# One attention layer on one core: the loop over pairs of batches is unrolled per batch, queries and keys are copied in order from two banks, and values pass through DRAM

## The chip, the core and the metric

The kernel runs on 1 core of one Trainium2 chip. The metric is device time in microseconds (us) of one launch. The engines are called PE (matmul), DVE (vector), ACT (scalar), POOL (GpSimd) and SP (which here issues DMA alone); PEld is PE's loading of weights. Each engine works through its own list of instructions in order, and semaphores tie the lists together.

## What is computed

The input is x of 16 batches (b), 250 rows and 128 features. Five layers follow each other: a causal filter that leaves L = 123 rows per batch, a linear attention with a small MLP, a mixture of 8 experts in which each expert picks rows, a softmax attention, and a mixture of 8 experts with one expert per row. Only the softmax attention and the layers at its two ends are touched:

```python
qkv = x @ w_qkv                                   # x: normalised rows, 16 x 123 x 128
q, k, v = jnp.split(qkv, 3, axis=-1)              # each 16 x 123 x 512
q = q.reshape(b, HEADS, n, HEAD_DIM)              # 8 heads of 64, a raw reshape of each batch
k = k.reshape(b, HEADS, n, HEAD_DIM)
v = v.reshape(b, HEADS, n, HEAD_DIM)
scores = jnp.einsum('bhnd,bhmd->bhnm', q, k) * jnp.exp(temperature)
scores = jnp.where(jnp.eye(n, dtype=bool), mask_value, scores)
attn = jax.nn.softmax(scores, axis=-1)
out = jnp.einsum('bhnm,bhmd->bhnd', attn, v)
out = out.reshape(b, n, HEADS * HEAD_DIM)
return out @ w_out + b_out
```

The reshape has no transpose in it: with row t and chunk j (j = 0..7, 64 columns each), element number t * 8 + j of a batch's list of 64-vectors goes to head (t * 8 + j) // 123. So a head is 123 consecutive vectors of the list ordered by t, then by j.

## The kernel before

All is in one function, one list of instructions per engine. The PSUM banks are ps0 to ps7 (512 columns each), and one large SBUF tensor, `arena`, holds nearly all other tiles.

The attention goes by pairs of batches, i = 0..7. Pair 0 and pair 7 are written out; pairs 1 to 6 run in a hardware loop on each engine. For a pair, PE does the following.

- `queries_keys(i, p)` and `values(i)` call `fill` (line 539): for 128 output columns and the 246 rows of both batches, three products in the fp32r type are added up, with the weights and the rows split in a high and a low part (`w_hi`, `w_lo`, `z_hi`, `z_lo`). POOL splits the weights (lines 1054, 1056) well ahead; ACT and DVE split the rows (L762, L1343).
- ACT copies the queries (`queries`, L897) and DVE the keys (`keys`, L1350), 64 x 492 at a time, from PSUM to SBUF. They read PSUM in order and write SBUF with a step of 8 elements, which puts the vectors into the order (t, j).
- ACT copies the values in the same way (`values`, L904, four copies per pair). PE then transposes them head by head (`values_across`, by the helper on L335), and ACT copies the result (`values_rows`, L911).
- `scores` (L569, L573): per quad of four heads a bf16 product that puts a large negative number on the diagonal, then four fp32 products. Each fp32 product shows as two instructions in the trace.
- DVE takes the maxima (`maxima`, L1370, L1372), ACT the exponents with their sums (`exponents`, L918), DVE the reciprocals (L1386), POOL multiplies (L1071).
- `weights_across` (PE, L335) transposes the weights; DVE copies three of a pair's four quads back (L1402, L1408) and ACT one (L925).
- `weighted` (L602) multiplies weights and values, DVE copies the output (`output`, L1380), `project` (L608) multiplies by `w_out`, and DVE adds the result and the bias to h (L1419, L1420), which signals `h_l2`.

The order on PE within a pair sets which waits are seen: the last head of `weighted(i, 1)` waits until ACT has made all four copies of the next pair's values, and then come `values_across`, `scores` of the next pair's first batch and two times `project`.

After the last batch: the statistics of the next layer norm, its rows (`norm_[5]`), transposes, the `router` logits (L666), and on DVE the choice of an expert per row (from L1457). SP stores h and the normalised rows to DRAM (L311) when all is done, and the last layer gathers from there. The weights of the last layer (`fw1`, `fw2`, `fb`) are loaded by SP at the start of the attention.

Of the kernel before, what the change touches and what calls it, by code (L numbers as in the profile page):

```python
# [7 lines left out]
NB, LIN, D = 16, 250, 128  # L8
K = 128
L = LIN - K + 1  # L10
# [94 lines left out]
def build(nc, wt_d, xT_d, wa_d, wc_d, wb_d, fw1_d, fw2_d, fb_d, wqkv_d, c_d, out_d):  # L105
    ctx = ExitStack()
    with ctx:
# [8 lines left out]
        w_hi, w_lo = sb("w_hi", [128, NQKV], FR), sb("w_lo", [128, NQKV], FR)  # L116
# [4 lines left out]
        ps = [ctx.enter_context(nc.psum_tensor(f"ps{i}", [128, 512], F32)) for i in range(8)]  # L121
        rows_d = nc.dram_tensor("rows", [T, 2 * D], F32, kind="Internal").ap()

# [41 lines left out]
        wqkv = region(15, NQKV)  # L165
# [9 lines left out]
        vm, es, esT, oP = [], [], [], []  # L175
        qT, kT, vT = [arena[0:DH, o + 2 * CH * n:o + 2 * CH * (n + 1)] for n in range(3)]
        o += 6 * CH
        for _ in range(2):
            for lst, cols, parts in ((vm, F1, L), (es, CH, L), (esT, CH, L), (oP, GL, 128)):
                lst.append(arena[0:parts, o:o + cols])  # L180
                o += cols
        assert o <= 15 * 2048
# [48 lines left out]
        def sems(text):  # L231
# [5 lines left out]
        wa_in, wb_in, cc_in, fw_in, fb_in, wqkv_in, w_split, rows_st = sems(  # L237
            "wa_in wb_in cc_in fw_in fb_in wqkv_in w_split rows_st")
# [18 lines left out]
        qk_mm, vv_mm, q4_ev, k4_ev, v4_ev, vt_tr, vm_ev, sc4_mm, max_s, exp_s = sems(  # L257
            "qk_mm vv_mm q4_ev k4_ev v4_ev vt_tr vm_ev sc4_mm max_s exp_s")
        rec_s, es_n, es_tr, es_evA, es_evD, av_mm, o_ev, pr_mm, h_l2 = sems(
            "rec_s es_n es_tr es_evA es_evD av_mm o_ev pr_mm h_l2")  # L260
# [3 lines left out]
        z_lo_s = sem("z_lo_s")  # L264
# [8 lines left out]
        def qk_banks(i, half):  # L273

            at = 4 + 2 * half if isinstance(i, int) and i == 0 else 4 - 4 * half
            return ps[at:at + 2]

        def v_banks(i):

            return ps[4:6] if isinstance(i, int) and i == 0 else ps[0:2]  # L280

        def out_banks(p):

            return ps[4:6] if p == 0 else ps[2:4]

# [3 lines left out]
        def chunks(t, f):  # L289

            return t.rearrange("p (b t j) -> p j b t", b=2, j=J)[:, 2 * f:2 * f + 2]
# [3 lines left out]
        def _(sp):  # L295
# [9 lines left out]
            sp.dma_start(wqkv, wqkv_d).then_inc(wqkv_in, 16)  # L305

            def by_tokens(dst, src, signal):

                d = dst.rearrange("(b l) c -> l b c", b=NB)
                for lo, hi in ((0, 120), (120, L)):  # L310
                    sp.dma_start(d[lo:hi], src[lo:hi]).then_inc(signal, 16)  # L311


            sp.wait_ge(sc_mm, NB)
            sp.wait_ge(w_split, 2)
            sp.dma_start(fw1, fw1_d).then_inc(fw_in, 16)
            sp.dma_start(fw2, fw2_d).then_inc(fw_in, 16)
            sp.dma_start(fb, fb_d).then_inc(fb_in, 16)
            sp.wait_ge(h_l2, NB)
            by_tokens(rows_d[:, D:], h, rows_st)  # L320
            sp.wait_ge(norm_[5], G)
            by_tokens(rows_d[:, 0:D], z, rows_st)
# [7 lines left out]
        def _(pe):  # L330
# [199 lines left out]
            def z_across_1(g):  # L530
                group_to_features(g, z, norm_[4], ps[g], z_tr[2])

            def fill(bank, i, col0):


                for n in range(2):
                    cols = slice(col0 + n * 128, col0 + (n + 1) * 128)
                    for m, (w, zz) in enumerate(((w_hi, z_hi), (w_hi, z_lo), (w_lo, z_hi))):
                        last = mm(bank[:, n * P2:(n + 1) * P2], w[:, cols], zz[:, bass.ds(i * P2, P2)],  # L539
                                  start=m == 0, stop=m == 2)  # L540
                return last

            def queries_keys(i, p):

                first = isinstance(i, int) and i == 0
                if p == 0 and not first:
                    pe.wait_ge(vm_ev, i * 2)
                for n in range(2):
                    fill(qk_banks(i, p)[n], i, (2 * p + n) * 256).then_inc(qk_mm, 1)

            def values(i):
                before = 2 if isinstance(i, int) and i == 0 else i * 4 + 4
                pe.wait_ge(q4_ev, before)
                pe.wait_ge(k4_ev, before)
                for n in range(2):
                    fill(v_banks(i)[n], i, 2 * J * DH + n * 256).then_inc(vv_mm, 1)

            def values_across(i):

                for p in range(2):  # L560
                    for hh in range(J):
                        last = tr(ps[4 + p][0:L, hh * DH:(hh + 1) * DH], col(vT, p * J + hh))
                    last.then_inc(vt_tr, 1)

            def scores(i, p):

                for q in range(2):
                    bank = ps[2 * p + q]
# [7 lines left out]

            def weights_across(i, p):

                b = i * 2 + p
                if p == 0 and not (isinstance(i, int) and i == 0):  # L580
                    pe.wait_ge(h_l2, b)
                for q in range(2):
# [1014 lines left out]
```

## Time and profile before

| what | value |
| --- | --- |
| median of 3 runs | 531.22 us (528.14 to 537.1) |
| span of the profiled execution | 526.3 us |
| PE busy / PEld busy | 404.7 us (77%) / 329.9 us (63%) |
| DVE / ACT / POOL busy | 281.4 us (53%) / 256.6 us (49%) / 156.6 us (30%) |
| mean granted TensorE clock | 0.847 |
| bytes by DMA | 20.48 MB, mean 39 GB/s |

The profiled execution's own time is shown as its span, from the first to the last instruction; the runs' times lie 1.8 to 10.8 us above it, the median 4.9 us. A granted clock of 1.00 is 2.4 GHz, of 0.50 it is 1.2 GHz. A row of the timeline gives start, length, engine, line, operation, output<-input, count and in brackets the idle time before with what ended it; a row of grouped instructions gives the count, then busy us and the mean ns of one.

### The profile page before, as it was taken

The page shows a single profiled execution, that of the slowest core. Times are in us where ns is not written, and L with a number is a line of the kernel's source. Part 1 is how long each engine was busy: PE and PEld are TensorE (multiplying, and loading weights), DVE is VectorE, ACT ScalarE, POOL GpSimd, SP SyncE. Part 2 cuts the span into 40 slices and gives each one's busy share as a digit, 9 for nine tenths or more (in the row PEclk, how much of TensorE's full clock was granted, in tenths as well). Part 3 has the DMA queues.
Part 4 walks back from the last instruction along what each step waited for, and adds up shares of the span by engine and source line. Part 5 has one row for each costly group of instructions (what it writes and reads, how often), then busy time and mean ns, then how long its engine had stood idle before and what let it go on. Part 6 is the DMA issues. An engine that isn't in the chain of part 4 may idle for free.

```text
span 526.3 us, 7369 instructions
## 1 busy us (share of the span) xinstructions
PE 404.7 (77%) x2369; PEld 329.9 (63%) x2370; DVE 281.4 (53%) x750; ACT 256.6 (49%) x610; POOL 156.6 (30%) x196
## 2 busy tenths in 40 slices
PE   0276996925399987989897979797979772689884
PEld 0166994415365577878786878787878662356653
DVE  6976575492543465636455463636363727244442
ACT  1434525636163259956656565748393450233331
POOL 1337305086160041302011111111020520467763
PEclk9999998975599998687879796969696975699998
DMA  8500000000000029000000000000000060212220
GB/s 339 219 0 1 1 1 2 0 0 0 2 0 0 1 62 431 28 0 1 1 1 0 0 0 0 0 0 0 0 0 1 0 153 2 60 51 70 62 58 9
DMA packets 7707, 20.48 MB, mean 39 GB/s; under 512 B 1078, under 2 KB 5145, under 8 KB 7172
## 3 DMA queue, kind: packets, MB, share of 16 engines
q1 hardware_dynamic: 5844, 16.17, 8.3%
q0 software_dynamic: 1840, 4.03, 2.8%
q8 instruction: 12, 0.20, 0.2%
q14 instruction: 11, 0.09, 0.1%
HBM read 17.17 MB, written 3.52 MB: 39 GB/s over the span
## 4 chain that ended last, share of the span: by engine, by line
PE 48%; DVE 21%; ACT 11%; issue 8%; POOL 7%; DMA 4%; DVEq 0%; POOLq 0%; ACTq 0%
PE ps L335 10%; PE ps L573 9%; PE ps L608 5%; ACT arena L904 5%; PE ps L602 3%; DMA arena<-rows,take 3%; PE ps L539 3%; PE ps L487 2%; PE ps L569 2%; PE ps L510 2%; DVE st L1119 2%; POOL out L1096 2%; DVE arena L1157 2%; ACT arena L768 2%; DVE arena L1402 2%
## 5 line engine op out<-in xcount | busy, mean ns | idle before, releaser
L335 PE MATMUL ps<-cc,arena 64*123 64x64 f32 (+6 forms) x563 | 90.3, 304 | 64.6 <-ACT arena L768 23.1
L335 PEld LDWEIGHTS ps<-cc,arena 64*123 64x123 f32 (+6 forms) x563 | 75.1, 186 | 94.2 <-issue 47.5
L1071 POOL TENSOR_TENSOR arena<-arena,sums 123x492 f32<-123x492 f32 x32 | 32.2, 1006 | 182.5 <-DVE sums L1386 182.5
L918 ACT ACTIVATE arena<-ps,mx,ksc 123x123 f32<-123x123 f32 x128 | 55.9, 449 | 44.1 <-DVE mx L1372 44.1
L573 PE MATMUL ps<-arena 64*123 64x123 f32 x256 | 50.1, 355 | 0.0
L573 PEld LDWEIGHTS ps<-arena 64*123 64x123 f32 x256 | 42.5, 252 | 10.5 <-issue 10.5
L602 PE MATMUL ps<-arena 123*64 123x123 f32 x256 | 32.0, 272 | 21.8 <-ACT arena L904 14.5
L1370 DVE TENSOR_REDUCE mx<-ps 123x4 f32<-123x492 f32 x32 | 21.4, 670 | 43.6 <-PE ps L573 43.6
L602 PEld LDWEIGHTS ps<-arena 123*64 123x64 f32 x256 | 26.6, 136 | 25.9 <-ACT arena L904 16.2
L1380 DVE COPY arena<-ps 64x246 f32<-64x246 f32 x64 | 25.9, 405 | 23.7 <-PE ps L602 23.0
L768 ACT ACTIVATE arena<-arena,shift,rs 123x128 f32<-123x128 f32 x64 | 26.3, 482 | 20.2 <-POOL shift L1016 20.2
L904 ACT ACTIVATE arena<-ps 64x492 f32<-64x492 f32 x32 | 33.8, 1056 | 4.5 <-PE ps L539 4.0
L967 ACT ACTIVATE arena<-ps 128x128 f32<-128x128 f32 x23 | 6.4, 278 | 57.8 <-PE ps L335 57.8
L1350 DVE COPY arena<-ps 64x492 f32<-64x492 f32 x32 | 32.5, 1086 | 2.4 <-issue 1.2
L897 ACT ACTIVATE arena<-ps 64x492 f32<-64x492 f32 x32 | 32.5, 1113 | 1.1 <-PE ps L539 1.0
L1009 POOL TENSOR_SCALAR shift<-mv 123x4 f32<-123x4 f32 x20 | 6.8, 341 | 86.7 <-DVE mv L1122 85.9
L608 PE MATMUL ps<-wb_sb,arena 128*123 128x128 f32 x128 | 31.1, 429 | 0.5 <-DVE arena L1380 0.5
L1086 POOL DMA_INDIRECT arena<-rows,take x23 | 22.7, 989 | 28.2 <-DVE take L1492 21.5
L608 PEld LDWEIGHTS ps<-wb_sb,arena 128*123 128x123 f32 x128 | 29.4, 320 | 2.4 <-issue 1.7
L539 PE MATMUL ps<-z_hi,w_hi 128*128 (+1 forms) x96 | 30.2, 315 | 0.6 <-DVE z_lo L1343 0.6
L1096 POOL DMA_INDIRECT out<-arena,give x23 | 23.1, 1005 | 21.7 <-DVE arena L1516 15.7
L704 PE MATMUL ps<-arena 128*128 x46 | 26.4, 658 | 3.0 <-issue 2.5
(224 smaller groups left out, 865.0 us busy)
## 6 DMA issues: line engine op xcount, KB each, us to landing
arena<-fw SPq DMA_DIRECT2D x2, 2048.0 KB, 10.5
arena<-fb SPq DMA_DIRECT2D x1, 2560.0 KB, 18.7
wb_sb<-wb SPq DMA_DIRECT2D x1, 2392.0 KB, 14.5
arena<-xT SPq DMA_DIRECT2D x4, 500.0 KB, 6.9
rows<-arena SPq DMA_DIRECT2D x2, 960.0 KB
arena<-wc SPq DMA_DIRECT2D x1, 832.0 KB, 8.1
arena<-wqkv SPq DMA_DIRECT2D x1, 768.0 KB, 15.9
wa_sb<-wa SPq DMA_DIRECT2D x1, 709.5 KB, 6.5
```

Of the source, the lines that this page charges most:

```text
L335: return nc.tensor.transpose(out, in_, ident[0:p, 0:p])
L539: last = mm(bank[:, n * P2:(n + 1) * P2], w[:, cols], zz[:, bass.ds(i * P2, P2)], start=m == 0, stop=m == 2)
L573: last = mm(bank[0:L, a * L:(a + 1) * L], col(qT, p * J + hh), col(kT, p * J + hh), start=False, stop=True, skip_group_check=True)
L602: last = mm(out_banks(p)[hh // 4][0:DH, (hh % 4) * L:(hh % 4 + 1) * L], vm[p][:, hh * DH:(hh + 1) * DH], col(esT[p], hh), start=True, stop ...
L608: last = mm(ps[6 + p][0:L, 0:D], oP[p].rearrange("p (t m) -> p m t", m=4)[:, m, :], B("wout")[:, m * D:(m + 1) * D], start=m == 0, stop=m ...
L768: last = fn(dst[:, b, :], src_of(b), ACT.Identity, bias=shift[:, b:b + 1], scale=rs[:, b:b + 1])
L897: fn(chunks(qT, 2 * p + q), bank[0:DH, 0:2 * P2].rearrange("p (j b t) -> p j b t", j=2, b=2), ACT.Copy).then_inc(q4_ev, 1)
L904: fn(vT.rearrange("p (b t j q) -> p j b t q", b=2, j=4, q=2)[:, 2 * n:2 * n + 2, :, :, q], v_banks(i)[n][q * DH:(q + 1) * DH, 0:2 * P2].re ...
L918: last = fn(col(es[p], hh), ps[2 * p + q][0:L, a * L:(a + 1) * L], ACT.Exp, bias=mx[:, p, 1, hh:hh + 1], scale=ksc[0:L, 0:1], accum_out=su ...
L1071: nc.gpsimd.tensor_tensor(half, half, sums[:, p, 1, 4 * q:4 * q + 4, None].to_broadcast([L, 4, L]), ALU.mult).then_inc(es_n, 1)
L1096: nc.gpsimd.indirect_dma_start(out_d, bass.IndirectOffsetOnAxis(ap=give[:, t:t + 1], axis=0), ot[t % 4], None, bounds_check=T - 1, oob_is_ ...
L1350: V.tensor_copy(chunks(kT, 2 * p + q), bank[DH:128, 0:2 * P2].rearrange("p (j b t) -> p j b t", j=2, b=2))\
```

## The change

The attention is written out for all 16 batches, with no loop, and one batch at a time. PE's turn for batch b is: scores of b+1, projection of b-1, transposes of the weights of b, queries and keys of b+2, weighted values of b, values of b+2. Queries and keys come from plain fp32 products, 8 per batch, into banks 0 and 1 (eight blocks of 128 columns); one copy per batch reads both banks across the blocks and writes SBUF in order. Values come from one fp32 product with 512 columns; ACT copies them to `v_tok`, SP stores them to DRAM and loads them back by head. All copies of transposed weights are DVE's. POOL adds the output bias to h ahead of time. Statistics, norm, transposes, router logits and the stores of rows for the last layer start group by group (4 batches) inside the attention, and the weights of the last layer are loaded after values 3, 5 and 7.

```diff
-        w_hi, w_lo = sb("w_hi", [128, NQKV], FR), sb("w_lo", [128, NQKV], FR)
+        w_hi, w_lo = sb("w_hi", [128, 9 * D], FR), sb("w_lo", [128, 9 * D], FR)
+        wqkv = sb("wqkv_sb", [128, NQKV])
+        v_d = nc.dram_tensor("v_rows", [NB, L * F1], F32, kind="Internal").ap()
...
+        def by_position(p0):
+            return psum[p0:p0 + DH, 0:1024].rearrange("p (j t) -> p t j", j=J)[:, 0:L, :]
+        def in_order(t):
+            return t.rearrange("p (t j) -> p t j", j=J)
...
+            def values_by_head(b):
+                p, n = b % 2, 32 * (b // 2 + 1)
+                sp.wait_ge(v4_ev, b + 1)
+                by_tokens(v_d[b].rearrange("(t c) -> t c", t=L), v_tok[p], v_st[p])
+                sp.wait_ge(v_st[p], n)
+                if b >= 2:
+                    sp.wait_ge(av_mm, 2 * (b - 1))
+                by_tokens(vm[p].rearrange("n (h d) -> n h d", h=J), v_d[b].rearrange("(h n d) -> n h d", h=J, n=L), v_ld[p])
...
+            for b in range(NB):
+                if b + 1 < NB:
+                    scores(b + 1)
+                if b:
+                    project(b - 1)
+                weights_across(b)
+                if b + 2 < NB:
+                    queries_keys(b + 2)
+                weighted(b)
+                if b + 2 < NB:
+                    values(b + 2)
+                if b in (1, 3):
+                    z_across_1((b + 3) // 2)
+                if b in (8, 12):
+                    z_across_2((b - 8) // 4)
+                if b in (9, 13):
+                    router((b - 9) // 4)
...
+            for b in range(NB):
+                if b + 1 < NB:
+                    exponents(b + 1)
+                if b + 2 < NB:
+                    queries(b + 2)
+                    values(b + 2)
...
+            for b in range(NB):
+                if b + 1 < NB:
+                    maxima(b + 1, 0)
+                if b:
+                    add_attention(b - 1)
+                if b + 1 < NB:
+                    maxima(b + 1, 1)
+                weights_back(b)
+                if b + 1 < NB:
+                    reciprocals(b + 1, 0)
+                if b + 2 < NB:
+                    keys(b + 2)
+                if b + 1 < NB:
+                    reciprocals(b + 1, 1)
+                output(b)
+                if b in (5, 9, 13):
+                    stats_5((b - 5) // 4)
+                if b in (9, 13):
+                    logits((b - 9) // 4)
```

The three loops are PE's, ACT's and DVE's. Before, this is what stands on PE behind the last copies of a pair's values (loop body; L602 weighted values, L335 transposes of values, L569 and L573 scores, L608 projection):

```order
L602 MATMUL ps<-arena 64x123 [waits es_evA,es_evD]
L602 MATMUL ps<-arena 64x123 x6
L600 REGISTER_ALU
L602 MATMUL ps<-arena 64x123 [waits o_ev,v4_ev]
L335 MATMUL ps<-cc,arena 123x64 x16
L569 MATMUL ps<-negd,identb 123x492
L573 MATMUL ps<-arena 123x123 x4
L569 MATMUL ps<-negd,identb 123x492
L573 MATMUL ps<-arena 123x123 x4
L608 MATMUL ps<-wb_sb,arena 123x128 x4
```

Now a whole turn of PE, for b = 5, is this (L580 and L584 scores, L621 projection, L351 transposes of weights, L561 queries and keys):

```order
L580 MATMUL ps<-negd,identb 123x492 [waits exp_s,k4_ev,q4_ev]
L584 MATMUL ps<-arena 123x123 x4
L580 MATMUL ps<-negd,identb 123x492 [waits exp_s]
L584 MATMUL ps<-arena 123x123 x4
L621 MATMUL ps<-wb_sb,arena 123x128 [waits h_l2,o_ev]
L621 MATMUL ps<-wb_sb,arena 123x128 x3
L351 MATMUL ps<-cc,arena 123x123 [waits o_ev,es_n]
L351 MATMUL ps<-cc,arena 123x123 x3
L351 MATMUL ps<-cc,arena 123x123 [waits o_ev,es_n]
L351 MATMUL ps<-cc,arena 123x123 x3
L561 MATMUL ps<-arena,wqkv_sb 128x123 [waits k4_ev,q4_ev,z_ev2]
L561 MATMUL ps<-arena,wqkv_sb 128x123 x7
```

Behind them the turn ends with the weighted values (L605) and the values of b+2 (L570); v_ld1 is the load from DRAM:

```order
L605 MATMUL ps<-arena 64x123 [waits es_ev,v_ld1]
L605 MATMUL ps<-arena 64x123 x3
L605 MATMUL ps<-arena 64x123 [waits es_ev]
L605 MATMUL ps<-arena 64x123 x3
L570 MATMUL ps<-wqkv_sb,arena 123x512 [waits v4_ev]
```

The transposes of values are gone from PE, the wait for four copies (v4_ev, o_ev) in the middle of the weighted values is gone, and the values are waited for at v_ld, two turns after they are made. On ACT, the stretch behind the exponents was, per pair (L897 queries, L904 values, L911 transposed values):

```order
L897 ACTIVATE arena<-ps 64x2x246 [waits qk_mm]
L924 ISA
L925 ACTIVATE arena<-ps 123x492 [waits es_tr]
L904 ACTIVATE arena<-ps 64x2x246 [waits vv_mm]
L904 ACTIVATE arena<-ps 64x2x246
L902 REGISTER_ALU
L904 ACTIVATE arena<-ps 64x2x246 [waits vv_mm]
L904 ACTIVATE arena<-ps 64x2x246
L939 REGISTER_ALU
L911 ACTIVATE arena<-ps 123x512 [waits vt_tr]
L911 ACTIVATE arena<-ps 123x512
```

Now a turn of ACT is this (L905 exponents, L888 queries, L895 values):

```order
L905 ACTIVATE arena,sums<-ps,mx,ksc 123x123 [waits max_s,es_tr]
L905 ACTIVATE arena,sums<-ps,mx,ksc 123x123 x3
L905 ACTIVATE arena,sums<-ps,mx,ksc 123x123 [waits max_s]
L905 ACTIVATE arena,sums<-ps,mx,ksc 123x123 x3
L888 ACTIVATE arena<-ps 64x984 [waits qk_mm]
L895 ACTIVATE arena<-ps 123x512 [waits v_st1,vv_mm]
```

The queries' copy stands behind both quads of exponents, and PE's next scores wait for it (q4_ev).

## Rows read from the trace of the kernel before

**Rows 1.** The page's head: span of the profiled execution.
```profile
span 526.3 us, 7369 instructions
```
**Rows 2.** Busy time by stretch; last columns: PEclk, DMA share, GB/s.
```profile
194.40:423.04 228.64, 201.81 (x1240) 176.91 (x1240) 122.92 (x289) 146.29 (x370) 40.82 (x52) 0.81 0.07 30
277.54:304.84 27.30, 24.36 (x152) 21.36 (x152) 14.23 (x31) 16.78 (x44) 4.03 (x4) 0.81 0.00 0
...
287.00:297.00 10.00, 10.00 (x42) 8.61 (x41) 3.08 (x8) 4.79 (x18) 0.00 (x0) 0.50 0.00 0
297.50:304.00 6.50, 6.49 (x50) 5.72 (x49) 5.09 (x12) 4.26 (x13) 2.42 (x3) 1.00 0.00 0
```
**Rows 3.** The chain that ended last, in order of time: start, length, what.
```profile
173.01 1.61 PE ps L487 x4
...
250.05 1.91 PE ps L602 x16
...
386.74 1.91 PE ps L602 x16
...
408.91 1.86 ACT arena L918 x8
```
**Rows 4.** Timeline of one pair, PE and ACT.
```profile
281.23 4.30 ACT L904 ACTIVATE arena<-ps 64x492 f32<-64x492 f32 x4 [0.55 <-PE ps L539]
...
285.58 0.42 PE L602 MATMUL ps<-arena 123*64 123x123 f32 x2 [2.08 <-ACT arena L904]
...
288.54 0.67 PE L569 MATMUL ps<-negd,identb 123*123 123x492 bf16 x1
...
293.62 3.86 PE L608 MATMUL ps<-wb_sb,arena 128*123 128x128 f32 x16
...
297.31 0.37 PE L569 MATMUL ps<-negd,identb 123*123 123x492 bf16 x1
...
299.01 1.12 PE L573 MATMUL ps<-arena 64*123 64x123 f32 x8
```
**Rows 5.** Timeline of PE at full clock, outside the loop.
```profile
183.16 3.71 PE L335 MATMUL ps<-cc,arena 128*120 128x128 f32 x32 [0.81 <-DVE arena L1326]
...
415.88 1.91 PE L602 MATMUL ps<-arena 123*64 123x123 f32 x16 [0.76 <-DVE arena L1408]
417.72 2.06 PE L608 MATMUL ps<-wb_sb,arena 128*123 128x128 f32 x8
```
**Rows 6.** Grouped instructions, shapes kept apart, whole span.
```profile
L904 ACT ACTIVATE arena<-ps 64x492 f32<-64x492 f32 x32 | 33.8, 1056 | 4.5 <-PE ps L539 4.0
L1350 DVE COPY arena<-ps 64x492 f32<-64x492 f32 x32 | 32.5, 1086 | 2.4 <-issue 1.2 <-PE ps L539 0.8
L1380 DVE COPY arena<-ps 64x246 f32<-64x246 f32 x64 | 25.9, 405 | 23.7 <-PE ps L602 23.0
L1370 DVE TENSOR_REDUCE mx<-ps 123x4 f32<-123x492 f32 x32 | 21.4, 670 | 43.6 <-PE ps L573 43.6
L1372 DVE TENSOR_SCALAR mx<-mx,ksc 123x4 f32<-123x4 f32 x32 | 7.8, 243 | 1.1
L1408 DVE COPY arena<-ps 123x492 f32<-123x492 f32 x8 | 5.4, 671 | 5.8 <-PE ps L335 5.8
L925 ACT ACTIVATE arena<-ps 123x492 f32<-123x492 f32 x8 | 4.7, 582 | 5.9 <-PE ps L335 5.9
```
**Rows 7.** Timeline at the two ends of the attention.
```profile
194.41 0.64 PE L335 MATMUL ps<-cc,arena 123*128 123x123 f32 x4 [0.56 <-ACT arena L768]
...
422.75 0.29 DVE L1420 TENSOR_TENSOR arena<-arena,wb_sb 123x128 f32<-123x128 f32 x1
423.07 8.17 SPq L311 DMA_DIRECT2D rows<-arena  x4
...
433.57 0.29 DVE L1457 TENSOR_TENSOR sm<-ps,wb_sb 123x128 f32<-123x128 f32 x1 [8.85 <-PE ps L666]
```
**Rows 8.** DMA issues: the gather of 128 rows, median us to landing.
```profile
arena<-rows,take POOLq DMA_INDIRECT x23, 2.9
```

More of the change, by code:

```diff
@@ L543, in queries_keys @@
[L543 to L565, printed above, removed]
+                if g:
+                    pe.wait_ge(h_l1, G)
+                if g > 1:
+                    pe.wait_ge(h_l2, 2 * g - 3)
+                group_to_features(g, z, norm_[4], ps[7 if g else 2], z_tr[2])
@@ L661, in _ @@
-            attention(NB // 2 - 1, False)
-            def router(g):
-                pe.wait_ge(z_ev[3], g + 1)
-                for b in range(BG * g, BG * g + BG):
-                    last = mm(ps[4][0:L, b * NE:(b + 1) * NE], col(zT, b), B("wr"), start=True, stop=True)
-                last.then_inc(lg1_mm, 1)
-            group_to_features(2, z, norm_[5], ps[2], z_tr[3])
-            for g in range(3):
+            scores(0)
+            z_across_1(1)
+            queries_keys(1)
+            values(1)
@@ L913, in exponents, with features_1, features_2, queries @@
-            def exponents(i, p, quads):
-                for q in quads:
-                    act.wait_ge(max_s, (i * 2 + p) * 2 + q + 1)
+            def features_1(g):
+                evacuate(7 if g else 2, zT, z_tr[2], z_ev[2], g)
+            def features_2(g):
+                evacuate(7, zT, z_tr[3], z_ev[3], g)
+            def queries(b):
+                act.wait_ge(qk_mm, b + 1)
+                fn(in_order(qT[b % 2]), by_position(0), ACT.Copy).then_inc(q4_ev, 1)
+            def values(b):
+                act.wait_ge(vv_mm, b + 1)
+                if b >= 2:
+                    act.wait_ge(v_st[b % 2], 32 * (b // 2))
+                fn(v_tok[b % 2], ps[2][0:L, :], ACT.Copy).then_inc(v4_ev, 1)
@@ L921, in exponents @@
                     last.then_inc(exp_s, 1)
-            def weights_across(i):
-                act.wait_ge(es_tr, i * 4 + 3)
-                fn(esT[1][:, 0:4 * L], ps[6][0:L, 0:4 * L], ACT.Copy).then_inc(es_evA, 1)
-            def attention(i, ahead):
-                if not (isinstance(i, int) and i == 0):
-                    exponents(i, 0, (0, 1))
-                exponents(i, 1, (0,))
-                if ahead:
-                    queries(i + 1, 0)
-                exponents(i, 1, (1,))
-                if ahead:
-                    queries(i + 1, 1)
-                weights_across(i)
-                if ahead:
-                    values(i + 1)
-                    act.wait_ge(vt_tr, i * 2 + 4)
-                    values_rows()
@@ new lines, in output, with add_attention @@
+            def output(b):
+                dve.wait_ge(av_mm, 2 * b + 2)
+                if b:
+                    dve.wait_ge(pr_mm, b)
+                two = psum[0:DH, 5 * 512:7 * 512].rearrange("p (q c) -> p q c", q=2)
+                for par in range(2):
+                    last = V.tensor_copy(oP[par * DH:(par + 1) * DH, :].rearrange("p (q c) -> p q c", q=2),
+                                         two[:, :, par:4 * L:2])
+                last.then_inc(o_ev, 1)
+            def add_attention(b):
+                dve.wait_ge(pr_mm, b + 1)
+                dve.wait_ge(h_bias, b // BG + 1)
+                V.tensor_tensor(h[:, b, :], ps[7][0:L, 0:D], h[:, b, :], ALU.add).then_inc(h_l2, 1)
@@ new lines, in _ @@
+            keys(0)
+            maxima(0, 0)
+            maxima(0, 1)
+            keys(1)
+            reciprocals(0, 0)
+            reciprocals(0, 1)
+            for b in range(NB):
+                if b + 1 < NB:
+                    maxima(b + 1, 0)
+                if b:
+                    add_attention(b - 1)
[11 more added lines that the diff above has]
+                    stats_5((b - 5) // 4)
+                if b in (9, 13):
+                    logits((b - 9) // 4)
```

449 lines of the change are left out of this document (175 added, 274 removed).

## The prediction

> **What bounds the kernel now.** I read the busy time by stretch first, then the chain that ended last, then the timeline of one pair, then the groups for the price of each operation. The attention, from the first transposes of its input to the last sum into h, takes 423.04 - 194.41 = 228.6 us of the 526.3 us span [rows 1, 7], and it is the only large stretch that the change touches. In it PE is busy for 201.8 of 228.6 us, ACT for 146, DVE for 123, POOL for 41 [rows 2]: PE is the engine to watch, and the chain agrees, since the weighted values on PE return in it once per pair. Five pairs lie between 250.05 and 386.74 us [rows 3], so a pair takes 27.34 us and a batch 13.67.
>
> A busy PE is not a fast PE here, and the reader should see two leaks in the timeline. First, the last head of a pair's weighted values stands idle for 2.08 us until ACT has made four copies of values, 4.30 us long [rows 4]. Second, the granted clock is 0.50 (1.2 GHz) for ten microseconds soon after that idle time and 1.00 (2.4 GHz) before and after it, while PE is busy all along [rows 2]. What the low clock costs is seen in the scores, which the same rows hold at both levels: 293.62 - 288.54 = 5.08 us low, and 299.01 + 1.12 - 297.31 = 2.82 us high [rows 4].
>
> **One turn of PE after the change, at full clock.** The scores stay: 2.82 us. The projection stays and takes 2.06 us for its 8 instructions at full clock, against 3.86 us for 16 at half [rows 4, 5]; it hardly depends on the clock. Eight transposes of weights, at 3.71 / 32 = 0.116 us each [rows 5], make 0.93. The weighted values stay at 1.91 [rows 5]. Queries and keys are eight fp32 products of 123 columns, two instructions each as in the weighted values; 16 instructions at 1.91 / 16 cost 1.9. The values are one fp32 product of 512 columns: four instructions of 480 columns took 1.61 [rows 3], so two of 512 take 0.86. The sum is 2.82 + 2.06 + 0.93 + 1.91 + 1.9 + 0.86 = 10.5, and six changes from one kind to the next at about 0.1 us make 11.1 us, my estimate. Taken out are the three-part fills and the 16 transposes of values per pair; on PE's own account the turn is not much lighter than before. The gain is that nothing in it should wait, and so that the clock should not fall.
>
> **Does anything wait within those 11.1 us?** The order on DVE puts the second maximum of b+1 behind the sum of b-1, so one loop runs: scores 2.82, projection 2.06, sum 0.29 [rows 7], second maximum 0.67 + 0.24 [rows 6], four exponents 1.86 [rows 3], the queries' ordered copy, and then the next scores. With seven signals at 0.1 us that is 8.6 us plus the copy. The copy of 64 x 984 is in no row. From below, at the rate of reads and writes in order (492 in 0.58 us on ACT), it takes 1.0 us; from above, at the rate of writes with a step of 8 (492 in 1.06), 2.1 [rows 6]. I take 1.0, because DVE's output copy reads PSUM with a step of 2 and still takes 0.405 us for 246, the same 1.1 ns and a fixed part as the 0.671 for 492 in order [rows 6]; it was the stepped write that was slow, and that is removed. The loop is then 9.6 us, or 10.7 with the upper end: either way shorter than PE's 11.1, so the copy costs nothing as long as PE covers it, and beyond 2.5 us each microsecond of it is one per turn. The keys' copy on DVE (1.2 to 2.2 us) starts with the queries' one and has the same cover.
>
> The Trainium skill, "SBUF — State Buffer", section "Door 1: The DMA port swizzle", says that SBUF has 16-byte lines and PSUM 8-byte lines and that each access that goes to a new line pays. The slow stepped write agrees with it (1.086 us against 0.671 on DVE); the stepped read of PSUM does not, since each of its elements lies in a line of its own. By the page the ordered copy would not get cheaper, and the first rival below is what that would do.
>
> DVE's whole turn is two maxima 1.9, four copies of 492 elements (two of weights, two of output that read with a step of 2) 4 x 0.67 = 2.7, the keys 1.2 to 2.2, the sum 0.3 and two small reciprocals, about 7 us; ACT's is 3.7 + 2.1 + 0.6 at most, 6.4. Both have room for the statistics, norms and copies that move in from the end.
>
> **The values' way through DRAM.** SP issues two stores and, when they have landed, two loads per batch. No row shows the round trip. Bounds: SP took 8.17 us to issue 3936 pieces of 512 bytes [rows 7], so 984 pieces of 256 bytes take about 2.0; a gather of 128 rows lands after 2.9 us [rows 8]. Store 2.9, load 2.0 + 2.9: 7.8 us, and twice that, 15.6, as the upper end. Values of b+2 are copied 0.8 us after turn b, and needed 8.2 us into turn b+2, so the cover is 11.1 + 7.4 = 18.5 us. The three large loads for the last layer are now queued on SP between the values of 3 and 4, 5 and 6 and after 7; they delay a store by some five microseconds, still under 18.5. Cost zero, from both ends.
>
> **Sum.** Start: from 194.41 [rows 7], transposes 0.64, copy 0.6, queries and keys 1.9, ordered copy 1.2, scores 2.82, second maximum 0.9, exponents 1.86, copy 0.6, ordered copy 1.0, scores 2.82, transposes 1.1, queries and keys 2.0, weighted 2.0, values 1.0, and 1.5 for signals and the table of the exponent: turn 1 starts at 216.3. PE idles about 2 us ahead of the second scores, as it does before the fall in rows 4, and ten microseconds at half clock would add up to 6; I take 221. Turns 1 to 13 are full: 13 x 11.1 = 144.3. Four groups of transposes (0.64 each) and two of router logits (about 1.0 each) come in between: 4.6. The last two turns have nothing left to hide their chain: 9.2 to the end of the weighted values of 14, then output 1.5, projection 2.1, transposes 1.1, copy 0.4, weighted 1.9, output 1.5, projection 2.1, sum 0.4: 20.2. The last sum ends at 221 + 144.3 + 4.6 + 20.2 = 390.1, instead of 423.04: 32.9 us gained.
>
> Behind it, before, 10.5 us pass until the choice of experts begins [rows 7]; three of four groups are ready sooner now, and I take 2.2 off (between 0 and 3.5). What follows is unchanged, and the earlier stores of rows gain nothing: SP had issued them by 431.2 us, ahead of the choice of experts at 433.57 [rows 7], and the gather waits for that choice. The span becomes 526.3 - 35.1 = 491.2, and with the 4.9 us by which the median of the runs lies above this span, 496.1 us.
>
> **Rivals.**
> *The ordered copy is slow.* The many-bank read costs twice the slowest row, 4.2 us. The loop is 8.6 + 4.2 = 12.8 per turn, and 13 x 1.7 = 22 us are lost: 518. For it: no row reads PSUM with so large a step. Against it: the step of 2 is free.
> *The turn is shorter than I sum it.* If PE's instructions overlap across their kinds, the loop through ACT decides at 9.6: 13 x 1.5 = 20 us less, 476. For it: my 0.1 us per change is a guess. Against it: rows 2 show PE at 6.49 of 6.50 us busy at full clock, with no slack to find.
> *The in-order engines trade one wait for another* and a batch still takes 13.67: 13 x 2.57 = 33 us are lost, 529. For it: DVE's and ACT's lists are in order, and the sum of b-1 stands ahead of the second maximum. Against it: each loop I find is under 11.1.
> *The clock stays low, and the kernel is slower.* At half clock the turn is 5.08 + 2.1 + 1.9 + 3.8 + 3.8 + 1.7 = 18.4 less the overlaps, some 18.1, or 7.0 more. Five turns of 13 eat the gain; seven make it 496 + 49 = 545, slower by 2.6%. For it: the fills are the densest work that PE had in the loop, and they go; the clock stayed at 0.50 for ten busy microseconds in each pair. Against it: each fall follows idle time of two microseconds, and it came back during a projection.
> *Values come late.* From a round trip of 18.5 us on, a turn is the trip less 7.4; at 20.5 it is 13.1, and the time 522. The trip would have to be 2.6 times my sum.
>
> **How the numbers follow.** The forecast (turns of 10.4 to 11.8, 487 to 506 us) has 0.65; the shorter turn 0.10; the slow copy 0.12; no gain 0.05; the low clock 0.06; late values 0.02. Leaving out no gain, low clock, late values and the far parts of the first two rivals, about 0.17 in all, the range is 478 to 521. Faster by more than 2% means under 520.6 us (2% is about what a measurement of this kernel tells from no change): the forecast, the shorter turn and most of the slow copy, 0.86. Within 2%: no gain and the rests, 0.08. Slower by more than 2%: the low clock, 0.06.
>
> **What would show it.** Right: the weighted values return every 11 us in the chain, PEclk is 1.00 from about 230 us to the end of the attention, ACT's copy of 64 x 984 takes 1.0 us, and no row of PE waits for v_ld. Wrong: idle time ahead of the scores that ends with ACT's or DVE's ordered copy; a clock of 0.50 within busy turns; weighted values released by a DMA; or a last sum into h later than 405 us.

## The result and the profile after

| | before | after |
|---|---|---|
| median of the runs, us | 530.24 (528.14 to 537.1, 4 runs) | 480.42 (473.7 to 480.64, 4 runs) |
| ratio | | 0.904, 95% interval 0.894 to 0.915 |
| span of the profiled execution, us | 526.3 | 478.5 |
| mean granted clock | 0.847 | 0.903 |

The change makes the kernel 9.6% faster. Some executions of a kernel take a per cent or more longer at a lower granted clock, so ratios here compare fast runs alone, while a median is that of all runs. The forecast was 496.1 us with a range of 478 to 521; the measured time lies at the range's lower end. The page's head after (it answers to [rows 1]):

```profile
span 478.5 us, 6909 instructions
```

Busy time by stretch after: the attention's turns, two of them, one of them, and the only fall of the clock between 222 and 368 us (these answer to [rows 2]; columns as there).

```profile
221.05:377.37 156.32, 152.01 (x1007) 130.19 (x1005) 88.33 (x202) 79.65 (x271) 36.43 (x43) 0.98 0.34 100
260.00:280.36 20.36, 20.36 (x138) 17.22 (x138) 12.78 (x33) 10.33 (x37) 4.02 (x5) 1.00 0.46 146
283.00:293.18 10.18, 10.18 (x70) 8.61 (x68) 5.82 (x13) 5.16 (x18) 3.47 (x5) 1.00 0.38 132
316.00:317.00 1.00, 1.00 (x8) 0.69 (x7) 0.80 (x3) 0.00 (x0) 0.00 (x0) 1.00 0.54 168
317.50:320.50 3.00, 3.00 (x15) 3.00 (x15) 0.80 (x2) 1.58 (x8) 0.00 (x0) 0.50 0.37 84
```

PE, the second column, is busy for 20.36 of 20.36 us, where a pair had 24.36 of 27.30, and its clock is 1.00. The chain of work that ended last shows the same turn piece by piece; it answers to [rows 3]. L605 is the weighted values, L570 the values, L580 and L584 the scores with their mask, L621 the projection, L351 the transposes, L561 queries and keys.

```profile
280.25 1.83 PE ps L605 x16
282.08 1.05 PE ps L570 x2
283.14 0.21 PE ps L580
283.35 1.05 PE ps L584 x8
284.39 0.35 PE ps L580
284.74 1.05 PE ps L584 x8
285.79 1.99 PE ps L621 x8
287.78 0.86 PE ps L351 x8
288.64 1.79 PE ps L561 x16
290.43 1.84 PE ps L605 x16
```

The chain cuts each piece off where the next takes over; there is no gap between them, and all are PE's: 290.43 - 280.25 = 10.18 us a turn, two of them 20.36 where a pair took 27.34. The new copies of queries and keys (L888, L1321) and the values' copy in one piece (L895), in the groups by shape; they answer to L904 and L1350 in [rows 6]:

```profile
L1321 DVE COPY arena<-ps 64x984 f32<-64x984 f32 x16 | 18.9, 1184 | 9.4 <-PE ps L561 9.4
...
L888 ACT ACTIVATE arena<-ps 64x984 f32<-64x984 f32 x16 | 15.7, 980 | 4.9 <-PE ps L561 4.9
L895 ACT ACTIVATE arena<-ps 123x512 f32<-123x512 f32 x16 | 9.5, 596 | 23.7 <-PE ps L570 23.7
```

The end of the attention after, in DVE's timeline (L1357 is the last sum into h and answers to L1420 in [rows 7]; L1403 is the first step of the choice of experts that all four groups share, the logits' bias and maxima having been done group by group):

```profile
377.08 0.29 DVE L1357 TENSOR_TENSOR arena<-ps,arena 123x128 f32<-123x128 f32 x1 [2.15 <-PE ps L621]
...
386.94 0.29 DVE L1403 TENSOR_TENSOR sm<-sm,red 123x128 f32<-123x128 f32 x1
```

The same step in DVE's timeline before is L1459, two steps behind the L1457 of [rows 7]:

```profile
434.22 0.29 DVE L1459 TENSOR_TENSOR sm<-sm,red 123x128 f32<-123x128 f32 x1
```

The last sum ends at 377.37 us instead of 423.04, 45.7 us earlier, and of the span's 47.8 us that is nearly all.

### The profile page after: what moved, and what is told of

The parts are those of the page before. It is cut to its first block, busy times and chain, and to the rows that moved or that the text cites. A ratio compares the mean times of both kernels' runs of the same rounds, so it can differ in the third digit from the quotient of the medians.

```text
span 478.5 us, 6909 instructions
## 1 busy us (share of the span) xinstructions
PE 375.0 (78%) x2241; PEld 298.7 (62%) x2242; DVE 259.1 (54%) x696; ACT 204.1 (43%) x554; POOL 156.7 (33%) x198
## 4 chain that ended last, share of the span: by engine, by line
PE 60%; DVE 18%; ACT 7%; POOL 7%; issue 5%; DMA 3%; POOLq 0%; DVEq 0%; ACTq 0%
PE ps L351 9%; PE ps L584 7%; PE ps L621 7%; PE ps L605 6%; PE ps L561 6%; PE ps L699 3%; PE ps L570 3%; PE ps L714 3%; DMA arena<-rows,take 3%; PE ps L503 3%; PE ps L526 3%; DVE arena L1136 2%; ACT arena L763 2%; PE ps L580 2%; POOL rs L989 2%
## 5 line engine op out<-in xcount | busy, mean ns | idle before, releaser
L351 PE MATMUL ps<-cc,arena 123*123 123x123 f32 (+5 forms) x435 | 69.7, 298 | 60.8 <-ACT arena L763 21.7
L351 PEld LDWEIGHTS ps<-cc,arena 123*123 123x123 f32 (+5 forms) x435 | 57.1, 175 | 89.5 <-issue 48.3
L905 ACT ACTIVATE arena<-ps,mx,ksc 123x123 f32<-123x123 f32 x128 | 56.3, 450 | 46.2 <-DVE mx L1328 46.1
L584 PEld LDWEIGHTS ps<-arena 64*123 64x123 f32 x256 | 31.4, 191 | 10.4 <-issue 10.4
L584 PE MATMUL ps<-arena 64*123 64x123 f32 x256 | 37.6, 289 | 0.0
L621 PE MATMUL ps<-wb_sb,arena 128*123 128x128 f32 x128 | 33.2, 405 | 2.9 <-DVE arena L1350 2.9
L561 PE MATMUL ps<-arena,wqkv_sb 128*128 128x123 f32 x256 | 33.0, 285 | 0.7 <-ACT arena L757 0.7
L621 PEld LDWEIGHTS ps<-wb_sb,arena 128*123 128x123 f32 x128 | 29.9, 318 | 5.0 <-DVE arena L1350 3.3
L561 PEld LDWEIGHTS ps<-arena,wqkv_sb 128*128 128x128 f32 x256 | 31.5, 201 | 0.9 <-ACT arena L757 0.9
L605 PE MATMUL ps<-arena 123*64 123x123 f32 x256 | 30.9, 273 | 1.1 <-DVE arena L1341 1.0
L1075 POOL DMA_INDIRECT out<-arena,give x23 | 23.1, 1006 | 21.3 <-DVE arena L1460 16.4
L605 PEld LDWEIGHTS ps<-arena 123*64 123x64 f32 x256 | 27.2, 138 | 3.3 <-issue 1.8
L1451 DVE TENSOR_TENSOR arena<-ps,arena 128x512 f32<-128x512 f32 x23 | 15.9, 691 | 23.8 <-PE ps L699 23.2
L1350 DVE COPY arena<-ps 64x492 f32<-64x492 f32 x32 | 21.2, 662 | 10.5 <-PE ps L605 10.2
L1357 DVE TENSOR_TENSOR arena<-ps,arena 123x128 f32<-123x128 f32 x16 | 4.7, 291 | 38.7 <-PE ps L621 38.7
## 6 DMA issues: line engine op xcount, KB each, us to landing
arena<-fb SPq DMA_DIRECT2D x1, 2560.0 KB, 11.2
```

What stands on the lines that cost most here:

```text
L351: return nc.tensor.transpose(out, in_, ident[0:p, 0:p])
L561: last = mm(psum[:, j * 128:j * 128 + L], wqkv[:, j * 128:(j + 1) * 128], col(zT, b), start=True, stop=True)
L584: last = mm(bank[0:L, a * L:(a + 1) * L], col(qT[b % 2], hh), col(kT[b % 2], hh), start=False, stop=True, skip_group_check=True)
L605: last = mm(ps[5 + q][0:DH, a * L:(a + 1) * L], vm[b % 2][:, hh * DH:(hh + 1) * DH], col(esT, hh), start=True, stop=True)
L621: last = mm(ps[7][0:L, 0:D], oP.rearrange("p (t m) -> p m t", m=4)[:, m, :], B("wout")[:, m * D:(m + 1) * D], start=m == 0, stop=m == 3)
L905: last = fn(col(es[p], hh), ps[3 + q][0:L, a * L:(a + 1) * L], ACT.Exp, bias=mx[:, p, 1, hh:hh + 1], scale=ksc[0:L, 0:1], accum_out=sums[: ...
```

## The experiments

Theory A held that the gain is the wait that goes and the half clock that goes with it, and that the turn is then PE's own work. Each comparison is with the kernel before, run on the same chip at the same time.

**The values' copies alone.** The kernel before, with this line in ACT's four copies:

```diff
-vT.rearrange("p (b t j q) -> p j b t q", b=2, j=4, q=2)[:, 2 * n:2 * n + 2, :, :, q],
+vT.rearrange("p (j q b t) -> p j q b t", b=2, j=4, q=2)[:, 2 * n:2 * n + 2, q, :, :],
```

> The kernel before, with ACT's four copies of the values per pair written in one piece instead of every 32 bytes; it leaves out the reorder of the values, so its output has other values. Theory A (the gain of the change is the one wait of each pair, 2.08 us, and the half clock that follows it): the copies take about 0.6 us each instead of 1.06, the wait is nearly gone, the granted clock stays at 1.00 through the loop and a pair takes about 20.3 us (27.34 less 2.0 of wait, less the 5 us that about 10 us at half clock lose), so about 531 - 7 x 7.0 = 482 us, as good as the changed kernel. Rival B (the clock falls for another reason): the pair loses the wait alone, about 25.3 us, 517 us. Rival C (the gain lies in other parts of the change): within 2% of the kernel before.

Measured: 501.12 us, ratio 0.946 (0.939 to 0.953): between A and B. Its timeline of PE, one pair:

```profile
267.38 1.91 PE L602 MATMUL ps<-arena 123*64 123x123 f32 x16 [0.98 <-DVE arena L1402]
...
273.49 0.42 PE L602 MATMUL ps<-arena 123*64 123x123 f32 x2 [0.17 <-ACT arena L904]
273.84 1.93 PE L335 MATMUL ps<-cc,arena 64*123 64x64 f32 x16
...
291.15 1.91 PE L602 MATMUL ps<-arena 123*64 123x123 f32 x16 [0.86 <-DVE arena L1402]
```

The wait for ACT shrank from 2.08 to 0.17 us and the pair from 27.34 to 23.77, more than the wait itself: the time at half clock got shorter too, from about ten to seven microseconds per pair (it was 0.50 from 277.0 to 283). But it did not vanish. More than half of the whole gain is here.

**The copies of queries and keys as well.** The kernel of the run above, with one more line:

```diff
-return t.rearrange("p (b t j) -> p j b t", b=2, j=J)[:, 2 * f:2 * f + 2]
+return t.rearrange("p (j b t) -> p j b t", b=2, j=J)[:, 2 * f:2 * f + 2]
```

> e1_values_straight with the copies of queries and keys written in one piece too (the reorders of values, queries and keys are left out, so the output has other values). DVE's two copies of keys, 1.09 us each, stand ahead of its copy of the weights, for which TensorE still waited 1.0 us per pair; at about 0.67 each that wait falls to about 0.2. Theory A: idle time nearly gone, clock 1.00, pair 19.3 (23.8 less 1.0 idle less 3.5 lost at half clock) + 0.2 to 0.4 = 19.6, 501 - 7 x 4.2 = 472 us: the kernel before without its waits would be quicker than the changed one, whose two turns hold 20.36 us of work. Rival D (the narrow transposes bring the clock down, waits or not): only the 0.8 us go, 495 us.

Measured: 494.7 us, ratio 0.924 (0.912 to 0.936), what rival D expected. Two stretches of it, a pair without a fall and a fall:

```profile
263.55:285.14 21.59, 21.33 (x152) 18.99 (x153) 12.79 (x31) 12.94 (x45) 4.03 (x4) 1.00 0.00 0
295.50:301.50 6.00, 6.00 (x25) 5.41 (x25) 1.88 (x7) 3.70 (x16) 0.00 (x0) 0.50 0.00 0
```

A pair of the kernel before without waits and at full clock holds 21.33 us of PE's work (I had reckoned 19.3), 1.0 more than the two turns after. With a fall of 7 us a pair took 23.1. The clock still fell in three of the first six pairs, and again in the last ones, at about 0.3 us of idle time per pair.

**Are the narrow transposes, or the products in three parts, what brings the clock down?** Two runs on that. The changed kernel with transposes of the old kind added ahead of the values of each turn:

```diff
+pe.wait_ge(v4_ev, b + 2)
+for n in range(2):
+    for hh in range(J):
+        tr(ps[2][0:L, hh * DH:(hh + 1) * DH], col(qT[(b + 1) % 2], hh))
 values(b + 2)
```

> The changed kernel with sixteen transposes of 64 columns added to every turn ahead of the values (results unused), the kind that the kernel before has behind its wait. Theory A (idle time of TensorE brings its clock down): no idle time is added, so turns of 10.18 + 1.9 = 12.1 us at clock 1.00, 480 + 14 x 1.9 = 507 us (503 to 512). Rival D (those narrow transposes bring the clock down: in e1_values_straight it fell 3 us behind them, with only 0.2 us of idle time just ahead): the clock falls in the turns, 3.5 us lost each time, 530 us or more.

Measured: 504.91 us in a single run, as theory A expected, with turns of 12.04 us. PE's clock over a hundred microseconds of it:

```profile
231.50:334.50 103.00, 103.00 (x723) 88.91 (x723) 51.21 (x118) 46.44 (x156) 20.31 (x23) 1.00 0.36 114
```

Rival D falls; the clock fell once in all these turns, from 335 to 339 us. And the kernel with all copies written in one piece, with its three-part products made single:

```diff
-for m, (w, zz) in enumerate(((w_hi, z_hi), (w_hi, z_lo), (w_lo, z_hi))):
-    last = mm(bank[:, n * P2:(n + 1) * P2], w[:, cols], zz[:, bass.ds(i * P2, P2)], start=m == 0, stop=m == 2)
+last = mm(bank[:, n * P2:(n + 1) * P2], w_hi[:, cols].bitcast(F32),
+          z_hi[:, bass.ds(i * P2, P2)].bitcast(F32), start=True, stop=True)
```

> e10_all_copies_straight with one fp32 product in place of each product in three parts, as the changed kernel has them (the low parts are left out, and so are the reorders, so the output has other values). In e10_all_copies_straight the clock fell for about 7 us in three or four of seven pairs, with only 0.4 us of idle time per pair. Rival F (the products in three parts, whose instructions of 246 columns take 0.115 us each, bring the clock down, and the change helps because they go): clock 1.00 from pair to pair, pair 21.2 + 12 x 0.08 = 22.2 us, 494.7 + 7 - 10 = 492 us. Theory A (idle time alone): as many falls as in e10_all_copies_straight, 502 us.

Measured: 499.74 us, ratio 0.942 (0.932 to 0.952). Ahead of a fall and in it:

```profile
250.26:276.00 25.74, 25.73 (x168) 22.10 (x167) 14.69 (x36) 14.18 (x45) 4.03 (x4) 1.00 0.00 0
...
277.00:289.00 12.00, 12.00 (x44) 10.00 (x43) 4.59 (x13) 5.81 (x25) 2.01 (x2) 0.50 0.00 0
```

Rival F falls: the clock went to 0.50 in four of the first six pairs. The time is near theory A's number, but not for its reason, since PE had been busy for 25.73 of 25.74 us ahead of this fall. Idle time alone doesn't explain the falls of the old order of work.

**Idle time put into the changed kernel.** Four more copies of the queries, one behind the other, then three:

```diff
-fn(in_order(qT[b % 2]), by_position(0), ACT.Copy).then_inc(q4_ev, 1)
+for n in range(4):
+    fn(in_order(qT[b % 2]), by_position(0), ACT.Copy).then_inc(act_n, 1)
+    act.wait_ge(act_n, 2 * G + 4 * b + n + 1)
+fn(in_order(qT[b % 2]), by_position(0), ACT.Copy).then_inc(q4_ev, 1)
```

> The changed kernel with ACT making the copy of the queries five times, one after the other, so that the next scores wait. The added 4.2 us less a slack of 1.5 make an idle time of about 2.7 us of TensorE in every turn. Theory A (an idle time like that of the kernel before brings the clock to 0.50 behind it): turns of 16 to 19 us with much of each at half clock, 560 us or more. Rival (the clock of the kernel before fell for another reason than the wait): turn 12.9 us at clock 1.00, about 520 us.

> As e8_queries_five_times with one copy fewer: about 1.4 us of idle time of TensorE in every turn instead of 2.3, a full-clock turn of 11.6 us. Theory A with a fall only behind single waits of about 2 us: clock 1.00, 480 + 15 x 1.4 = 501 us. Theory A with falls behind shorter waits as well, only less often: between, 510 to 535 us with falls in some of the turns. No dependence on the wait's length: falls as often as in e8_queries_five_times, 535 us or more.

Measured, a single run each: 549.6 us, between the two numbers that were expected and nearer to A's 560, and 518.33 us, within A's second range. PE's timeline of the first, and its busy time behind the wait:

```profile
303.06 1.12 PE L570 MATMUL ps<-wqkv_sb,arena 128*123 128x512 f32 x2
306.43 0.42 PE L580 MATMUL ps<-negd,identb 123*123 123x492 bf16 x1 [2.25 <-ACT arena L891]
306.78 2.01 PE L584 MATMUL ps<-arena 64*123 64x123 f32 x8
...
319.62 1.12 PE L570 MATMUL ps<-wqkv_sb,arena 128*123 128x512 f32 x2
```

```profile
307.00:316.50 9.50, 9.50 (x41) 8.65 (x42) 3.27 (x8) 3.70 (x16) 0.56 (x1) 0.50 0.70 236
```

A wait of 2.25 us per turn and the clock falls, here just after PE's return; this turn is 16.56 us, and those in which it did not fall took 12.9. With one copy fewer it fell in seven of thirteen turns. A turn of 12.90 us at full clock with five copies, and behind it one of 13.95 us with a fall and one of 11.88 at full clock with four, each from one start of the scores to the next:

```profile
248.86 0.42 PE L580 MATMUL ps<-negd,identb 123*123 123x492 bf16 x1 [1.82 <-ACT arena L891]
...
261.76 0.42 PE L580 MATMUL ps<-negd,identb 123*123 123x492 bf16 x1 [2.50 <-ACT arena L891]
```

```profile
305.90 0.42 PE L580 MATMUL ps<-negd,identb 123*123 123x492 bf16 x1 [1.23 <-ACT arena L891]
...
319.85 0.42 PE L580 MATMUL ps<-negd,identb 123*123 123x492 bf16 x1 [1.23 <-ACT arena L891]
...
331.73 0.42 PE L580 MATMUL ps<-negd,identb 123*123 123x492 bf16 x1 [1.07 <-ACT arena L891]
```

So idle time that is put in does bring the clock down, less of it in fewer turns, and A's first part holds.

**The projection ahead of the scores.** `project(b - 1)` in front of `scores(b + 1)`:

> The changed kernel with the projection of the batch before put ahead of the next scores, so that TensorE comes to it about 2.75 us earlier in the turn. The output copies then end about 0.4 us after the values: an idle time of about 0.5 us in every turn. Theory A (idle as short as that costs only itself): turn 10.7 us, clock 1.00, 480 + 14 x 0.5 = 487 us (482 to 492). Rival (any idle time of each turn brings the clock down): about half of each turn at half clock, 530 us or more.

Measured: 496.27 us, ratio 0.939 (0.928 to 0.950), above A's 482 to 492 and far under the rival's 530. The turn took 10.82 us, 0.64 more than before the edit (9 us in all), with 0.38 of idle time ahead of each projection:

```profile
274.04 2.06 PE L621 MATMUL ps<-wb_sb,arena 128*123 128x128 f32 x8 [0.38 <-DVE arena L1350]
...
284.86 2.06 PE L621 MATMUL ps<-wb_sb,arena 128*123 128x128 f32 x8 [0.38 <-DVE arena L1350]
...
319.87 2.03 PE L621 MATMUL ps<-wb_sb,arena 128*123 128x128 f32 x8 [1.32 <-DVE red L1367]
```

The clock fell once in the full turns, from 322.5 to 329.5 us, behind a wait of 1.32 us for the router's sums, and sooner in the last turns than in the changed kernel; that is most of the rest of the 16 us.

**Parts of the change undone, or done alone.** The loops of the kernel before written out; queries and keys copied by head again (reads `"p (j t) -> p j t"` with 984 written every 32 bytes); the weighted values taken from `v_tok`, without DRAM and without the reorder; the groups' norms, logits and stores all behind the attention.

> The kernel before, with the loop over six pairs written out on all four engines; order, waits and instructions stay as they are. Theory A: pair of 27.3 us as before, within 1% (526 to 536 us). Rival (writing out is itself part of the gain, the loops' register work and jumps held the engines): faster, by up to the 6 x 2 us of waits at the pairs' seams, about 517 us.

> The changed kernel, with the copies of queries and keys read in the bank's order and written every 32 bytes, as the kernel before wrote them. Theory A (the turn of 10.18 us is TensorE's own work, the copies lie beside it): the copies take about 2.1 us instead of 0.98 (ACT) and 1.18 (DVE); the queries are then there at 292.8 in the turn whose scores begin at 293.0, so 0 to 0.3 us per turn, 480 to 485 us. Rival (the quicker copies carry a good part of the gain): about 1 us per turn, 495 us or more.

> The changed kernel without the round trip through DRAM: the weighted sums take the values as ACT copied them; it leaves out the reorder of the values, so its output has other values. Theory A: no change, 476 to 484 us, since TensorE never waits for the trip and the turn is its own work. Rival (the trip's transfers disturb something that the trace does not name, or the wait for it bounds the turn): faster by 5 us or more.

> The changed kernel with the last norm, the transposes, the router's logits and the stores of all four groups of batches put after the attention. Theory A (little of the gain is from here): ACT has 4 x 2.5 us of norms and copies after the last sum instead of 2 x 2.5, and about 1.6 us of TensorE's work leaves the turns: 480 + 5 - 1.6, about 484 us (481 to 490). Rival (the early tail carries a good part of the gain): 15 us or more, 495 us.

| run | us | ratio to before |
|---|---|---|
| loops written out | 535.77 | 1.005 (0.997 to 1.014) |
| copies by head | 482.12 | 0.904 (0.895 to 0.913) |
| no DRAM trip | 477.15 | 0.900 (0.893 to 0.907) |
| late tail | 488.95 | 0.923 (0.914 to 0.933) |

Writing out is no part of the gain, and the trip through DRAM costs nothing that can be measured. The copies by head took 1.6 times as long on DVE and twice as long on ACT, and PE did not wait for them; the last line is PE's busy time over most of the turns:

```profile
L1321 DVE COPY arena<-ps 64x984 f32<-64x984 f32 x16 | 31.1, 1945 | 8.6 <-PE ps L561 8.6
...
L888 ACT ACTIVATE arena<-ps 64x984 f32<-64x984 f32 x16 | 31.1, 1944 | 2.5 <-PE ps L561 2.5
...
230.00:366.00 136.00, 136.00 (x919) 116.02 (x919) 88.73 (x184) 86.61 (x253) 32.03 (x36) 1.00 0.36 107
```

What counts in the change is thus not that these copies are quicker but where they stand: each has a turn's cover, where the values' copies before had none. The late tail costs 8.5 us, more than the 4 expected but inside the expected 481 to 490: in its trace the four groups' logits come 4.1 us apart, each through one bank.

**A version that beats both.** If the turn is PE's work, the easiest part to cut is the projection: eight weight loads that read every fourth element. The output copies write the four parts apart instead:

```diff
-oP.rearrange("p (t m) -> p m t", m=4)[:, m, :],
+oP[:, m * L:(m + 1) * L],
...
-two = psum[0:DH, 5 * 512:7 * 512].rearrange("p (q c) -> p q c", q=2)
+half = L // 2
 for par in range(2):
-    last = V.tensor_copy(oP[par * DH:(par + 1) * DH, :].rearrange("p (q c) -> p q c", q=2), two[:, :, par:4 * L:2])
+    rows = oP[par * DH:(par + 1) * DH, :].rearrange("p (m t) -> p m t", m=4)
+    for q in range(2):
+        c0 = (5 + q) * 512 + 4 * q
+        src = psum[0:DH, c0:c0 + 8 * half].rearrange("p (t m n) -> p m t n", m=4, n=2)[:, :, :, par]
+        V.tensor_copy(rows[:, :, q * (half + 1):q * (half + 1) + half], src)
+    c0 = 5 * 512 + 8 * half
+    src = psum[0:DH, c0:c0 + 48].rearrange("p (q c) -> p q c", q=2)[:, :, par:4:2]
+    last = V.tensor_copy(rows[:, :, half:half + 1].rearrange("p (q m) t -> p q (m t)", q=2), src)
```

> The changed kernel with the output copies writing each of the four parts of the attention's output in one piece, so that the projection's weight loads read neighbouring elements instead of every fourth (6 small copies on DVE in place of 2). Theory A (TensorE bounds the turn; its eight loads of 0.318 us per projection fall to about 0.14): projection 1.9 -> about 0.95 us, turn 9.2 us, 480 - 16 x 0.95 = 465 us (462 to 470). Rival (another engine's loop bounds the turn, or DVE's copies become late): 475 us or more.

Measured: 465.57 us (463.27 to 467.3), ratio 0.881 (0.871 to 0.890), below the changed kernel's interval. Its timeline of PE, the projection in its groups from 250 to 360 us, and PE's busy time over most of the turns:

```profile
280.54 1.14 PE L621 MATMUL ps<-wb_sb,arena 128*123 128x128 f32 x8
...
289.79 1.14 PE L621 MATMUL ps<-wb_sb,arena 128*123 128x128 f32 x8
```

```profile
L621 PE MATMUL ps<-wb_sb,arena 128*123 128x128 f32 x96 | 13.6, 285 | 1.7 <-DVE arena L1357 1.7
L621 PEld LDWEIGHTS ps<-wb_sb,arena 128*123 128x123 f32 x96 | 11.3, 185 | 3.2 <-DVE arena L1357 1.9
...
222.00:349.40 127.40, 127.40 (x947) 106.97 (x946) 84.63 (x242) 75.66 (x259) 32.29 (x37) 1.00 0.39 117
```

The same loads in the groups of the changed kernel:

```profile
L621 PEld LDWEIGHTS ps<-wb_sb,arena 128*123 128x123 f32 x128 | 29.9, 318 | 5.0 <-DVE arena L1350 3.3
```

The turn is 9.25 us, and the 0.93 us that it lost came off the time: 16 x 0.93 = 14.9, and the medians differ by 14.9. That the two agree to the tenth is luck, since the four runs of the changed kernel alone spread over 7 us. PE's work bounds the turn, shown; in the full turns PE still waits for nothing. Only in the last two turns does it wait for DVE's small copies, 1.70 us for each of the last two projections where it waited 1.43 before the edit.

## Why the prediction was right, and where its steps failed

*What bounds the kernel, and the sign.* Right. The two leaks that it named are most of the gain: by the account at the end of this section they are 5.2 of the 7.0 us per pair (2.1 the wait, 3.1 the half clock), and the one edit that closes the first of them gives 5.4 of the 9.6%. About another 0.9 is a second wait of each pair, for DVE's copies of the transposed weights, which it did not name:

```profile
277.54 1.91 PE L602 MATMUL ps<-arena 123*64 123x123 f32 x16 [0.96 <-DVE arena L1402]
```

That the time lies in the range is in part luck: it lies under the 487 to 506 us that the forecast's own turns of 10.4 to 11.8 us made, and the range reached down to it only because it took in part of the rival of the shorter turn, which had a chance of 0.10.

*The turn of 11.1 us.* The step that failed, and almost the whole of the miss. Most parts of the sum, 10.5 us, were read as pieces from a first start to a last end; in a row they overlap. In PE's timeline after, the transposes begin at 297.80 us and the projection ahead of them ends at 297.96:

```profile
295.90 2.06 PE L621 MATMUL ps<-wb_sb,arena 128*123 128x128 f32 x8
297.80 1.02 PE L351 MATMUL ps<-cc,arena 123*123 123x123 f32 x8
```

Measured from start to start the parts make 10.18 (the projection 1.90 where 2.06 was taken, the scores 2.75 for 2.82; only the values were dearer, 0.96 for 0.86). And "six changes from one kind to the next at about 0.1 us" cost nothing. 13 turns x 0.92 = 12.0 us of the 12.7 by which the span of 491.2 was too long. The rival of the shorter turn had the cause right (instructions overlap across their kinds) and its limit wrong. That PE was busy for 6.49 of 6.50 us did not speak against it, since pieces that overlap show as busy too.

*The loop through ACT, 9.6 us.* Too long by 0.8. With five copies of the queries the turn at full clock was 12.90 us and with four 11.88, 1.02 apiece, so the loop with one would be 8.8. Which of its terms was too large, the seven signals at 0.1 us among them, was not taken apart. It changed nothing here, since PE's turn covers either.

*The ordered copies.* 1.0 us on ACT taken, 0.980 measured; 1.2 on DVE, 1.184. That the stepped write was slow and the stepped read was not holds: 1945 ns against 1184 on DVE for the same 64 x 984. The Trainium skill, "SBUF — State Buffer", section "Door 1: The DMA port swizzle", gives PSUM lines of 8 bytes and says that access there which is not contiguous slows matmuls. Read as a rule for copies too, as the prediction read it, it would have made the read across both banks dear; these rows do not agree with that, on either engine.

*The DRAM trip at nothing.* Right: the run without it differs by 3 us in 480, inside the intervals, and in the trace after PE never waits for the loads.

*Start, extras and last turns.* Turn 1 began at 221.05 (221 forecast), the 4.6 us between turns measured 4.0, of which some 0.8 are the fall of the clock at 317 us, and the last two turns 20.0 (20.2).

*The tail.* From the last sum to the same step of the choice of experts it took 434.22 - 423.04 = 11.2 us before and takes 386.94 - 377.37 = 9.6: 1.6 gained, not 2.2, inside the bounds of 0 to 3.5.

*The clock.* The forecast was right and its reason only in part. The step "each fall follows idle time of two microseconds" was true of the trace before, and idle time put in brought falls back. But in the old order of work the clock fell with PE busy for 25 us on end, and after the change it fell once at 317 us with no idle time ahead of it, which is the prediction's own sign of being wrong, "a clock of 0.50 within busy turns"; it lasted 3.4 us and cost about 0.8. The runs with copies by head, without the DRAM trip and with the straight projection show no fall in their full turns, so this one does not belong to the order of work as such. The Trainium skill, "TensorE: Matmul & The Clock Gate", "Part 1: The HAM clock gate", says that the clock is set by how busy TensorE has been recently; the rows agree for the waits put in, and do not for these falls. What the rival of the low clock had for it, that the dense fills go, did not count: with the reordering copies out of the way, the old order lost its clock in four of six pairs with single products and in three with the products in three parts.

Per pair the account is: 27.34 - 20.36 = 6.98 us, of which 2.9 are idle time [rows 2], 1.0 is lighter work (21.33 - 20.36), and the 3.1 that remain are put down to half the clock; of these the scores alone lose 5.08 - 2.82 = 2.26 [rows 4]. What stays open is why the old order of work still loses its clock when nothing waits. Narrow transposes put into the new order brought none of these falls, and the falls of the old order came without the three-part products too; what is left, as two projections in a row or the way in which light and dense work is grouped within a pair, wasn't tried.

## What to carry to other kernels

Price a wait of TensorE at its own length plus the half clock behind it: a wait shorter by 1.9 us gave 27.34 - 23.77 = 3.6 us per pair here. Where PE is bound to be the limit, sum its work from start to start of each kind, with nothing for the changes between them, and then look for weight loads that step through SBUF, which cost 0.93 us of a turn of 10.18 here. Copies that reorder took the shorter time here where they stepped in PSUM and wrote SBUF in one piece (1184 ns against 1945 on DVE), but once they have a turn's cover even that is worth nothing that the runs can tell (480.42 against 482.12 us).

## What the runs showed that was not expected

- A weight load of 123 columns that reads every fourth fp32 element takes 318 ns in the projection, one that reads neighbours 185; from start to start the eight instructions fall from 1.90 to 0.97 us. The Trainium skill, "TensorE: Matmul & The Clock Gate", section "LDWEIGHTS (loading the stationary operand)", lets the time of a load go by its number of columns; with the same columns these rows differ by 1.7 times.
- Half the clock hardly touches such a projection: 2.16 us in the changed kernel at 0.50, 2.06 at 1.00. The row at half clock:

```profile
317.50 2.16 PE L621 MATMUL ps<-wb_sb,arena 128*123 128x128 f32 x8
```

- The clock can fall from 1.00 to 0.50 with PE busy for 25.73 of 25.74 us ahead of it, and stay there for twelve.
